# One tile of 128 gathered rows in each octet: by SyncE row by row, not by GpSimd

## The chip, the cores and the metric

One core of a Trainium2 chip runs the whole program. The metric is the device time of one execution in microseconds; the kernel before takes 4004.32 us, the median of 3 runs (4004.1 to 4009.0).

## The reference

A graph network of two layers works on 12500 nodes with 128 features and 200000 edges that are sorted by their target `dst`. Cut to what matters:

```python
h = relu(layernorm(x))
# layer 0
x_edge = h[src] * (edge_attr_6 @ W_rbf.T)
out = zeros.at[dst].add(x_edge)
x = x + silu(out @ W1.T + b1) @ W2.T + b2
# layer 1
h = relu(layernorm(x))
msg = silu(concat(h[src], h[dst], edge_attr_16) @ W1 + b1) @ W2 + b2
agg = segment_sum(msg, dst)
out = x + silu(concat(h, agg) @ W3 + b3) @ W4 + b4 + h
```

In both layers every edge needs one row of 128 floats at the node number `src`.

## The kernel before, in words

**Tiling.** The edges are cut into 196 chunks (`N_CHUNKS`) of 1024 edges, the last of 320. A chunk is 8 tiles (`K`) of 128 edges, one edge to a partition. Four chunks (`RING`) are a group and use the four slots of the ring buffers `gath`, `lhs`, `win_b` and `idst`; eight are an octet, and 24 octets and one last group make a sweep. With this input one sweep is made in each layer. A chunk's targets lie in a window of 112 nodes.

**One chunk.** SyncE loads the chunk's numbers into `idst` (8 columns of `src`, 8 of `dst`) and its edge features into `lhs`, in layer 1 also the window's rows of `b_table` into `win_b` at an address that it reads from `base_i` (`load_chunk`, L398 to L411). GpSimd gathers 8 tiles of rows from `h_table` (layer 0) or `a_table` (layer 1) into `gath`, one indirect DMA for each tile (`gather_group`, L510). TensorE makes the 8 products of the edge features in `ps_pre` (L1114, L1117); VectorE multiplies (layer 0) or adds (layer 1) them to the gathered rows in one operation (`mix`, L916), and builds a one-hot of the targets in the window (L895, L901). In layer 1 ScalarE applies SiLU to the messages (L710). TensorE sums the messages by target (L1134), in layer 1 also the degrees (L1139); ScalarE copies the sums (L600), TensorE projects them (L1149) and VectorE adds them to `acc` (L926).

**Order and waits.** Each engine runs its own stream, written out by hand; a loop over octets holds the eight steps of an octet. SyncE loads chunk c only after the sum of chunk c−4 (`summed`, waited for at L401), and goes on strictly in order. GpSimd waits for the ids of a chunk, TensorE's next products follow its sums of the chunk before. Between the steps lie parts of a node block of the next stage, one block to an octet: SyncE's part is to store two blocks and to load one in layer 0, and to store one and load one in layer 1 (L220, L363). The first 8 chunks of layer 0 are gathered ahead, from x, by a path of their own.

**Waits that count.** A DMA adds 16 to its semaphore when it is done; `gathered_count` tells how far a ring slot's semaphore must have come for chunk c. It assumes 8 gathers to a chunk.

Of the kernel before, what the change touches and what calls it, by code (L numbers as in the profile page):

```python
# [23 lines left out]
I32 = mybir.dt.int32  # L24
ALU = mybir.AluOpType
# [34 lines left out]
assert OCTETS * 2 + 1 == GROUPS and LEFT == 2  # L60
HEAD_LHS, HEAD_IDS = RING * CHUNK, 2 * RING * CHUNK
HEAD_COLS = HEAD_IDS + OCTET * 2 * K
assert TAIL_K * TAIL_ROWS == TAIL and GROUPS * RING == N_CHUNKS and MIN_P * 3 == FULL


def gnn_kernel(nc, x, dst, ids, ids_tail, rbf, rbf_tail, ef, ef_tail, w_rbf_t, w1_t, b1, w2_t, b2,
# [7 lines left out]
    with ExitStack() as ctx:  # L74
# [21 lines left out]
        gath = sb("gath", [P, RING, K, HID])  # L96
        lhs = sb("lhs", [P, RING, CHUNK])
        onehot = sb("onehot", [P, 2, K, WINDOW])
        win_b = sb("win_b", [P, RING, HID])
        idst = sb("idst", [P, RING, 2 * K], I32)  # L100
        rel = sb("rel", [P, 2, K])
# [152 lines left out]
        xh_in = sem("xh_in")  # L254


        summed = sems("summed", 2)
        ids_loaded = [sems(f"ids_loaded{l}_", RING) for l in range(2)]
        feats_loaded = [sems(f"feats_loaded{l}_", RING) for l in range(2)]
# [66 lines left out]

        LAST = "last"

        def number(i):
            return GROUPS - 1 if i is LAST else i  # L330

        def following(i, r):


            if r + 1 < RING:
                return i, r + 1
            return None if i is LAST else (i + 1, 0)

        def apart(layer, i):
# [7 lines left out]
        def gathered_count(layer, q, i, r):  # L347

            if apart(layer, i):
                return 16 * K * (q + 1)  # L350
            return 16 * K * (number(i) - (0 if layer else 2)) + 16 * shape_of(i, r)[0]

        block = ctx.enter_context(nc.Block())

# [2 lines left out]
        def _(sp):  # L357
# [36 lines left out]
            def load_chunk(layer, q, i, r, slot_used=RING):  # L394
# [10 lines left out]
                else:  # L405
# [5 lines left out]
                    sp.dma_start(win_b[0:WINDOW, r, :], b_table[bass.ds(base, WINDOW), :]  # L411
                                 ).then_inc(feats_loaded[1][r], 16)

            def store_first(j):

                sp.wait_ge(a_ready, j + 1)
                store_nodes(sp, a_table, j * BT, BT, a_stage, a_stored)
                sp.wait_ge(xh_ready, done(j + 1))
                store_nodes(sp, xh_table, j * BT, BT, x_block[:, :], xh_stored)
# [16 lines left out]
            def edge_sweeps(layer, store_block, load_next):  # L436

                with sp.Fori(0, n_sweeps) as q:

                    sp.wait_ge(window_ready[layer], q + 1)  # L440
                    sp.sem_inc(waited["sp"], 1)
                    if layer == 0:
                        with sp.If(q > 0):
                            for s in range(OCTET):
                                load_chunk(layer, q, s // RING, s % RING)
                            for r in range(RING):
                                load_chunk(layer, q, 2, r)
                        with sp.If(q < 1):
                            for r in range(RING):
                                load_chunk(layer, q, 2, r, slot_used=OCTET)  # L450
                    else:
                        for s in range(OCTET + RING):
                            load_chunk(layer, q, s // RING, s % RING)
                    for r in range(RING):
                        load_chunk(layer, q, 3, r)
                    with sp.Fori(2, OCTETS) as p:
                        for s in range(OCTET):
                            load_chunk(layer, q, 2 * p + s // RING, s % RING)
                            if s == RING:
# [12 lines left out]
                store_block(BLOCKS - 1)  # L472
# [11 lines left out]
        def _(pool):  # L484
# [18 lines left out]
            def gather_group(layer, table, q, i):  # L503
                for r in range(RING):
                    k, rows = shape_of(i, r)

                    pool.wait_ge(ids_loaded[layer][r], 16 * (q * GROUPS + number(i) + 1))
                    pool.sem_inc(waited["pool"], 1)  # L508
                    for t in range(k):
                        pool.indirect_dma_start(  # L510
                            out=gath[0:rows, r, t, :], out_offset=None, in_=table,
                            in_offset=bass.IndirectOffsetOnAxis(ap=idst[0:rows, r, t:t + 1], axis=0),
                        ).then_inc(gathered_sem(layer, i, r), 16)
# [9 lines left out]
            def edge_sweeps(layer, table):  # L523
                pool.sem_inc(counted_anew[layer], 1)
                if layer == 0:
                    pool.wait_ge(early_ids_loaded, 16)
                    for c in range(RING):
                        gather_early(c)

                    pool.wait_ge(extremes_ready, 4)  # L530
                    for c in range(RING, OCTET):
                        gather_early(c)
                n_sweeps = sweeps(pool)
                if layer == 0:
                    pool.wait_ge(h_stored, H_STORES)
                with pool.Fori(0, n_sweeps) as q:
                    if layer == 0:
                        with pool.If(q > 0):
                            gather_group(layer, table, q, 0)
                            gather_group(layer, table, q, 1)  # L540
                    with pool.Fori(2 if layer == 0 else 0, GROUPS - 1) as i:  # L541
                        gather_group(layer, table, q, i)
                    gather_group(layer, table, q, LAST)
                    for r in range(RING):
                        pool.wait_ge(gathered[layer][r], gathered_count(layer, q, LAST, r))

                    pool.wait_ge(mixed[layer], done((q + 1) * N_CHUNKS))
                    pool.sem_inc(waited["pool"], 1)
                    nc.gpsimd.inc_swdge_sem(gathered[layer], [gathered_count(layer, q, LAST, r) for r in range(RING)],
                                            mode="sub")  # L550
                    pool.sem_inc(counted_anew[layer], 1)
# [7 lines left out]
        def _(act):  # L559
# [160 lines left out]
            with act.Fori(0, n_sweeps) as q:  # L720
                copy_turned(q, 0, 0)
                for s in range(OCTET):
                    step(q, s // RING, s % RING)
                with act.Fori(1, OCTETS) as p:
                    for s in range(OCTET):
                        step(q, 2 * p + s // RING, s % RING)
                        if s == 2:
                            with act.If(early > 0):

                                act.wait_ge(acc_added[1], done(q * N_CHUNKS + OCTET * p + LEAD))  # L730
                                silu_block(p - 1, 1, {})
                with act.If(early > 0):

                    act.wait_ge(acc_added[1], done(q * N_CHUNKS + OCTETS * OCTET - LAST_LEAD))
                    silu_block(BLOCKS - LEFT, 1, {})
                for r in range(RING):
                    step(q, LAST, r)
# [6 lines left out]
        def _(dve):  # L744
# [161 lines left out]
            def mix(layer, q, i, r, early_h=False):  # L906

                k, rows = shape_of(i, r)
                g = q * N_CHUNKS + RING * number(i) + r
                dve.wait_ge(products_ready[layer], g + 1)  # L910
                if early_h:
                    dve.wait_ge(edge_h_ready, g + 1)
                else:
                    dve.wait_ge(gathered_sem(layer, i, r), gathered_count(layer, q, i, r))
                gv = gath_of(RING * i + r) if early_h else gath[0:rows, r, 0:k, :]
                nc.vector.tensor_tensor(gv, gv, ps_pre[0:rows, 0:k, :], ALU.add if layer else ALU.mult  # L916
                                        ).then_inc(mixed[layer], 1)

            def add_window(layer, q, c):
                g = q * N_CHUNKS + c  # L920
# [61 lines left out]
            def edge_sweeps(layer, block_part, parts, last_parts):  # L982
# [19 lines left out]
                with dve.Fori(0, n_sweeps) as q:  # L1002
# [4 lines left out]
                        first_octet(q)  # L1007
                    with dve.Fori(1, OCTETS) as p:
                        for s in range(OCTET):
                            step(q, 2 * p + s // RING, s % RING)  # L1010
# [60 lines left out]
        def _(pe):  # L1071
# [137 lines left out]
            def edge_sweeps(layer, block_part, parts, last_parts):  # L1209
# [18 lines left out]
                with pe.Fori(0, n_sweeps) as q:  # L1228
# [4 lines left out]
                        first_octet(q)  # L1233
                    with pe.Fori(1, OCTETS) as p:
                        for s in range(OCTET):
                            step(q, 2 * p + s // RING, s % RING)
# [75 lines left out]
```

## Time and profile before

| | |
|---|---|
| runs | 4009.0, 4004.32, 4004.1 us; median 4004.32 |
| profiled execution, its own time | 4009.58 us |
| its span | 4007.8 us |
| granted TensorE clock, mean | 0.732 |
| busy: TensorE matmul, VectorE, ScalarE, GpSimd | 74%, 32%, 19%, 74% |

The rows come from that one profiled execution, so sums are made against its own 4009.58 us; it stands 5.3 us above the median. "Busy" leaves out register, branch, semaphore and DMA-issuing instructions: what SyncE does is seen only in its own views, where its instructions carry the name SPq. `FUSED_REGOPS`, `MOVE` and `ALU_OP` are register work, `TENSOR_LOAD` reads numbers from SBUF into registers, `DMA_DIRECT2D` issues a copy; its duration is the issue, not the transfer.

### The profile page before, as it was taken

What the parts mean: (1) busy time and instruction counts of PE and PEld (TensorE: products, weight loads), DVE (VectorE), ACT (ScalarE), POOL (GpSimd) and SP (SyncE); (2) the same over time, 40 slices, a digit from 0 to 9 for tenths busy, and PEclk for the clock granted to TensorE, in tenths of its full rate; (3) what the DMA queues carried; (4) which work ended last, traced back from release to release, by engine and by line L of the source; (5) the groups of instructions that cost most, each with busy time, mean ns of one, the idle gap of its engine ahead of it and who ended that gap; (6) DMA issues with size and microseconds to landing.
All of it is one profiled execution on the core that took longest, in us unless ns stands there. A gap on an engine that the chain in (4) does not pass through costs nothing.

```text
span 4007.8 us, 57198 instructions
## 1 busy us (share of the span) xinstructions
PE 2951.4 (74%) x17879; PEld 2669.6 (67%) x17879; DVE 1283.4 (32%) x2630; ACT 773.5 (19%) x1402; POOL 2957.9 (74%) x3143
## 2 busy tenths in 40 slices
PE   1888877778777788787757777777777677777777
PEld 1777766777776777676756666666666666666666
DVE  5533333333333333333322222222222222222222
ACT  5210110011001100110122222222222222222222
POOL 6577777777777777777757777777777777777776
PEclk9765566565656665656678888888888888888888
DMA  7122222222222222222322222222222222222222
GB/s 190 41 69 74 66 66 69 74 66 66 68 74 66 66 68 74 66 66 69 78 62 67 73 73 71 71 73 73 71 71 73 74 71 71 73 73 71 71 73 68
DMA packets 273041, 290.22 MB, mean 72 GB/s; under 512 B 119044, under 2 KB 217352, under 8 KB 271690
## 3 DMA queue, kind: packets, MB, share of 16 engines
q0 software_dynamic: 100096, 205.00, 20.2%
q1 hardware_dynamic: 158143, 65.59, 6.5%
q10 hardware_dynamic: 14765, 19.20, 1.8%
q8 instruction: 16, 0.26, 0.0%
q14 instruction: 21, 0.16, 0.0%
HBM read 257.47 MB, written 32.06 MB: 72 GB/s over the span
## 4 chain that ended last, share of the span: by engine, by line
POOL 69%; issue 25%; PE 2%; SPq 1%; DVE 1%; ACT 1%; DMA 1%; POOLq 0%; ACTq 0%; DVEq 0%
POOL gath L510 69%; SPq L379 1%; PE psum L1134 1%; PE psum L1114 1%; ACT nodes L578 1%; POOLq L541 0%; PE psum L1180 0%; DMA win_b<-in_m 0%; DVE gath L916 0%; DVE edge_stats L824 0%; DMA xh_table<-x_block 0%; POOLq L508 0%; DVE early_rows L916 0%; PE psum L1157 0%; PE psum L1160 0%
## 5 line engine op out<-in xcount | busy, mean ns | idle before, releaser
L510 POOL DMA_INDIRECT gath<-a_table,idst x1564 | 1477.7, 945 | 511.0 <-issue 476.3
L510 POOL DMA_INDIRECT gath<-h_table,idst x1500 | 1417.2, 945 | 501.7 <-issue 456.2
L1134 PE MATMUL psum<-onehot,gath 128*128 128x112 f32 x6192 | 1237.0, 382 | 397.2 <-DVE gath L916 396.3
L1134 PEld LDWEIGHTS psum<-onehot,gath 128*128 128x128 f32 x6192 | 1168.6, 290 | 431.5 <-DVE gath L916 401.0
L916 DVE TENSOR_TENSOR gath<-gath,psum 128x1024 f32<-128x1024 f32 x388 | 472.6, 1218 | 2574.1 <-DMA gath<-h_table,idst 1089.8
L1094 PE MATMUL psum<-ident_h,onehot 128*112 128x128 bf16 x1564 | 161.8, 263 | 566.9 <-DVE onehot L901 566.6
L1114 PE MATMUL psum<-w_rbf_s,lhs 6*128 6x128 f32 x3064 | 567.7, 355 | 0.0
L1114 PEld LDWEIGHTS psum<-w_rbf_s,lhs 6*128 6x128 f32 x3064 | 520.6, 260 | 33.5 <-issue 27.5
L1094 PEld LDWEIGHTS psum<-ident_h,onehot 128*112 128x112 bf16 x1564 | 134.4, 166 | 596.6 <-issue 596.6
L901 DVE TENSOR_TENSOR onehot<-rel,psum 128x896 f32<-128x896 f32 x392 | 425.0, 1084 | 14.7
L1117 PE MATMUL psum<-win_b,lhs 128*128 128x128 f32 x3128 | 419.0, 289 | 1.1 <-ACT lhs L705 1.1
L600 ACT COPY sums<-psum 128x112 f32<-128x112 f32 x392 | 95.7, 244 | 1641.1 <-PE psum L1134 1641.1
L1117 PEld LDWEIGHTS psum<-win_b,lhs 128*128 128x128 f32 x3128 | 381.7, 199 | 27.0 <-issue 11.3
L710 ACT ACTIVATE gath<-gath 128x1024 f32<-128x1024 f32 x196 | 206.6, 1054 | 765.7 <-DVE gath L916 765.7
L705 ACT CAST lhs<-psum 112x1024 f32<-112x1024 bf16 x196 | 197.8, 1009 | 249.4 <-PE psum L1094 245.3
L599 ACT COPY deg<-psum 1x112 f32<-1x112 f32 x196 | 47.2, 241 | 455.7 <-PE psum L1139 447.1
L1139 PE MATMUL psum<-onehot,ones_h 128*1 128x112 bf16 x1564 | 133.0, 239 | 0.0
L926 DVE TENSOR_TENSOR acc<-acc,psum 128x112 f32 x392 | 104.5, 266 | 55.7 <-PE psum L1149 49.2
L1149 PE MATMUL psum<-sums,w_s 128*128 128x112 f32 x392 | 113.6, 383 | 4.2 <-issue 3.8
L1149 PEld LDWEIGHTS psum<-sums,w_s 128*128 128x128 f32 x392 | 84.5, 260 | 43.1 <-issue 34.3
L1139 PEld LDWEIGHTS psum<-onehot,ones_h 128*1 128x1 bf16 x1564 | 93.4, 93 | 28.8 <-issue 17.0
L895 DVE TENSOR_SCALAR rel<-idst,win_lo 128x8 f32<-128x8 int32 x384 | 91.5, 238 | 6.4 <-DMA idst<-in_ids 5.3
(131 smaller groups left out, 1415.4 us busy)
## 6 DMA issues: line engine op xcount, KB each, us to landing
gath<-a_table,idst POOLq DMA_INDIRECT x1564
gath<-h_table,idst POOLq DMA_INDIRECT x1500
lhs<-in_ef SPq DMA_DIRECT2D x195, 64.0 KB, 2.1
win_b<-b_table SPq DMA_DIRECT2D x196, 56.0 KB, 1.9
idst<-in_ids SPq DMA_DIRECT2D x382, 8.0 KB
nodes<-in_x ACTq DMA_DIRECT2D x5, 1120.0 KB
h_table<-nodes ACTq DMA_DIRECT2D x5, 1120.0 KB
x_block<-in_x SPq DMA_DIRECT2D x25, 224.0 KB
```

Of the source, the lines that this page charges most:

```text
L510: pool.indirect_dma_start(out=gath[0:rows, r, t, :], out_offset=None, in_=table, in_offset=bass.IndirectOffsetOnAxis(ap=idst[0:rows, r, t: ...
L705: nc.scalar.copy(lhs[0:WINDOW, r, 0:k * rows], ps_oht[0:WINDOW, 0:k * rows]).then_inc(turned_copied, 1)
L710: nc.scalar.activation(gath[0:rows, r, 0:k, :], gath[0:rows, r, 0:k, :], ACT.Silu).then_inc(messages_ready, 1)
L901: nc.vector.tensor_tensor(onehot[0:rows, r % 2, 0:k, :], rel[0:rows, r % 2, 0:k].unsqueeze(2).broadcast_to([rows, k, WINDOW]), iota[0:rows ...
L916: nc.vector.tensor_tensor(gv, gv, ps_pre[0:rows, 0:k, :], ALU.add if layer else ALU.mult).then_inc(mixed[layer], 1)
L926: nc.vector.tensor_tensor(av, av, ps_proj, ALU.add).then_inc(acc_added[layer], 1)
L1094: last = nc.tensor.transpose(ps_oht[0:WINDOW, t * rows:(t + 1) * rows], oh[:, t, 1:2 * WINDOW:2], ident_h[0:rows, 0:rows])
L1114: last = nc.tensor.matmul(ps_pre[0:rows, t, :], feats[0:N_RBF, t * rows:(t + 1) * rows], w_rbf_s[:, :], start=True, stop=True)
L1117: last = nc.tensor.matmul(ps_pre[0:rows, t, :], lhs[:, r, t * rows:(t + 1) * rows], win_b[:, r, :], start=True, stop=True)
L1134: last = nc.tensor.matmul(ps_sum, messages[:, t, :], onehot[0:rows, r % 2, t, :], start=(t == 0), stop=(t == k - 1))
L1139: last = nc.tensor.matmul(ps_deg, ones_h[0:rows, :], oh[:, t, 1:2 * WINDOW:2], start=(t == 0), stop=(t == k - 1))
L1149: nc.tensor.matmul(ps_proj, w1_s[:, :], sums[:, :], start=True, stop=True).then_inc(projected[0], 1)
```

## The change

Tile 7 of chunk 4 (`SYNC_CHUNK`) of octets 1 to 23, 128 rows, is no longer gathered by GpSimd. SyncE reads its 128 row numbers into `sync_ids` on one partition at the start of the octet's loads, and behind each of the octet's eight chunk loads reads 16 of them into registers and issues 16 copies of one row each into the new tile `sync_rows`. For octet 1 half of the rows are fetched ahead of group 3. VectorE mixes 7 tiles of that chunk as before, waits for `sync_rows_landed` and mixes the eighth in an operation of its own. GpSimd's loop goes over octets, with 32 and 31 gathers, and the counts are adapted. `load_sync_ids(layer, p)` and `fetch_rows(layer, q, p, s)` are new.

```diff
+SYNC_CHUNK = 4
+SYNC_ROWS = P // OCTET
...
+        sync_rows = sb("sync_rows", [P, HID])
+        sync_ids = sb("sync_ids", [1, P], I32)
...
+            def load_sync_ids(layer, p):
+
+                c = OCTET * p + SYNC_CHUNK
+                sp.dma_start(sync_ids[:, :], ids[bass.ds(c * P, P), K - 1:K].rearrange("p k -> k p"), allow_slow_non_contiguous=True
+                             ).then_inc(sync_ids_loaded[layer], 16)
+
+            def fetch_rows(layer, q, p, s):
+
+                n = q * (OCTETS - 1) + p
+                sp.wait_ge(sync_ids_loaded[layer], 16 * n)
+
+                sp.wait_ge(mixed[layer], done(q * N_CHUNKS + OCTET * (p - 1) + SYNC_CHUNK + 1))
+                sp.sem_inc(waited["sp"], 1)
+                lo = s * SYNC_ROWS
+                _, rows = nc.values_load_multi_w_load_instructions(
+                    sync_ids[0:1, lo:lo + SYNC_ROWS], engines=(mybir.EngineType.SP,), min_val=0, max_val=N_NODES - 1,
+                    skip_runtime_bounds_check_because="node numbers")
+                table = a_table if layer else h_table
+                for e, row in enumerate(rows):
+                    sp.dma_start(sync_rows[lo + e:lo + e + 1, :], table[bass.ds(row, 1), :]
+                                 ).then_inc(sync_rows_landed[layer], 16)
...
+                    load_sync_ids(layer, 1)
+                    if layer:
+                        sp.wait_ge(a_stored, done(32 * BLOCKS))
+                    else:
+                        sp.wait_ge(h_stored, H_STORES)
+                    for r in range(RING):
+                        fetch_rows(layer, q, 1, r)
                     for r in range(RING):
                         load_chunk(layer, q, 3, r)
+                        fetch_rows(layer, q, 1, RING + r)
                     with sp.Fori(2, OCTETS) as p:
+                        load_sync_ids(layer, p)
                         for s in range(OCTET):
-                            load_chunk(layer, q, 2 * p + s // RING, s % RING)
+                            load_chunk(layer, q, group(s, p), s % RING)
+                            fetch_rows(layer, q, p, s)
...
-                    for t in range(k):
+                    for t in range(k - by_sync(i, r)):
                         pool.indirect_dma_start(
...
-                gv = gath_of(RING * i + r) if early_h else gath[0:rows, r, 0:k, :]
-                nc.vector.tensor_tensor(gv, gv, ps_pre[0:rows, 0:k, :], ALU.add if layer else ALU.mult
-                                        ).then_inc(mixed[layer], 1)
+                gathers = k - by_sync(i, r)
+                gv = gath_of(RING * i + r) if early_h else gath[0:rows, r, 0:gathers, :]
+                op = ALU.add if layer else ALU.mult
+                last = nc.vector.tensor_tensor(gv, gv, ps_pre[0:rows, 0:gathers, :], op)
+                if by_sync(i, r):
+                    dve.wait_ge(sync_rows_landed[layer], 16 * P * (q * (OCTETS - 1) + i[0]))
+                    last = nc.vector.tensor_tensor(gath[:, r, K - 1, :], sync_rows[:, :], ps_pre[:, K - 1, :], op)
+                last.then_inc(mixed[layer], 1)
```

`by_sync(i, r)` is 1 for that chunk and 0 for the others.

SyncE, layer 1, one step of the loop over octets. The kernel before:

```order
L398 ISA
L401 ISA [waits summed1]
L401 DMA idst<-in_ids 128x16
L407 ISA
L407 DMA lhs<-in_ef 16x1024
L410 ISA [waits b_stored]
L410 TENSOR_LOAD base_i
L410 ISA x2
L411 ISA
L411 DMA win_b<-b_table 112x128
L398 ISA
```

The same place with the change, from the features on (the lines of the copy before are now L428 to L441):

```order
L437 DMA lhs<-in_ef 16x1024
L440 ISA [waits b_stored]
L440 TENSOR_LOAD base_i
L440 ISA x2
L441 ISA
L441 DMA win_b<-b_table 112x128
L458 TENSOR_LOAD sync_ids [waits sync_ids_loaded1,mixed1]
L463 ISA
L463 DMA sync_rows<-a_table 1x128
L463 ISA
L463 DMA sync_rows<-a_table 1x128
```

The last pair stands there 16 times before the next step's ids. So one load of 16 numbers and 16 pairs of register work and DMA come between two chunk loads, and the wait for the next chunk's `summed1` stands behind them.

VectorE, layer 1, the step that mixes chunk 4 of an octet. The kernel before:

```order
L926 TENSOR_TENSOR acc<-acc,psum 128x112
L914 ISA [waits products_ready1]
L916 TENSOR_TENSOR gath<-gath,psum 128x1024 [waits gathered1_0]
L895 ISA [waits ids_loaded1_1]
L895 TENSOR_SCALAR rel<-idst,win_lo 128x8
```

And with the change:

```order
L997 TENSOR_TENSOR acc<-acc,psum 128x112
L980 REGISTER_ALU [waits products_ready1]
L984 TENSOR_TENSOR gath<-gath,psum 128x896 [waits gathered1_0]
L986 ISA
L987 TENSOR_TENSOR gath<-sync_rows,psum 128x128 [waits sync_rows_landed1]
L961 ISA [waits ids_loaded1_1]
L961 TENSOR_SCALAR rel<-idst,win_lo 128x8
```

The operation of 1024 elements has become one of 896 and one of 128, with a wait of its own between them; what follows on VectorE stands behind it as before.

## Rows read from the trace of the kernel before

**Rows 1.** The chain of work that ended last, shares by engine.
```profile
POOL 69%; issue 25%; PE 2%; SPq 1%; DVE 1%; ACT 1%; DMA 1%; POOLq 0%; ACTq 0%; DVEq 0%
```
**Rows 2.** Timeline of GpSimd, layer 0: start, us, instruction, idle before.
```profile
1004.45 0.94 POOL L510 DMA_INDIRECT gath<-h_table,idst  x1 [0.30 <-issue]
```
**Rows 3.** Busy time by stage, layer 0 and layer 1; behind POOL the granted clock.
```profile
160.00:2010.00 1850.00, 1474.25 (x7128) 1330.62 (x7128) 647.80 (x1396) 194.14 (x403) 1386.99 (x1468) 0.61 0.27 69
2060.00:3990.00 1930.00, 1378.63 (x10276) 1254.35 (x10276) 530.50 (x799) 488.85 (x797) 1459.42 (x1545) 0.84 0.28 72
```
**Rows 4.** SyncE's waits between 400 and 4000 us: total, times, longest.
```profile
SPq L401 <- PE psum L1139: 1382.6, 189, 13.8
SPq L401 <- PE psum L1134: 1326.9, 158, 10.5
```
**Rows 5.** SyncE's instructions by line: duration in ns, min/median/max.
```profile
L401 SPq DMA_DIRECT2D idst<-in_ids x382: 339/351/386, 97.1 to 3955.4; - x191
L369 SPq DMA_DIRECT2D dst_tail<-in_dst x1: 223/223/223, 1.9 to 1.9; - x1
L410 SPq TENSOR_LOAD <-base_i x196: 263/272/454, 2035.3 to 3966.3; - x196
L398 SPq FUSED_REGOPS  x311: 37/101/118, 71.7 to 3916.8; - x156
```
**Rows 6.** Timeline of SyncE's DMA issues, a chunk load in either layer.
```profile
1004.73 0.34 SPq L401 DMA_DIRECT2D idst<-in_ids  x1
1005.26 0.28 SPq L404 DMA_DIRECT2D lhs<-in_rbf  x1
...
2515.81 0.35 SPq L401 DMA_DIRECT2D idst<-in_ids  x1
2517.52 0.32 SPq L411 DMA_DIRECT2D win_b<-b_table  x1
```
**Rows 7.** The same view, block copies of an octet, layer 0.
```profile
1025.96 0.90 SPq L220 DMA_DIRECT2D a_table<-a_block  x2
1026.96 0.97 SPq L220 DMA_DIRECT2D xh_table<-x_block  x2
...
1037.02 0.83 SPq L363 DMA_DIRECT2D x_block<-in_x  x2
```
**Rows 8.** Landing of win_b's copies (line view of L411), and timeline rows of both layers.
```profile
DMA to landing us min/median/max: 1.7/1.9/2.2
1001.97 0.27 DVE L926 TENSOR_TENSOR acc<-acc,psum 128x112 f32 x1
1020.84 3.75 PE L1134 MATMUL psum<-onehot,gath 128*128 128x112 f32 x16 [3.29 <-DVE gath L916]
2509.71 1.06 ACT L710 ACTIVATE gath<-gath 128x1024 f32<-128x1024 f32 x1 [4.59 <-DVE gath L916]
2511.95 3.19 PE L1134 MATMUL psum<-onehot,gath 128*128 128x112 f32 x16
2515.07 0.56 PE L1139 MATMUL psum<-onehot,ones_h 128*1 128x112 bf16 x8
```
**Rows 9.** Timeline: mixes of chunks 12 (both layers), 188 and tail; chunk 12's ids.
```profile
166.07 0.34 SPq L401 DMA_DIRECT2D idst<-in_ids  x1
188.99 1.22 DVE L916 TENSOR_TENSOR gath<-gath,psum 128x1024 f32<-128x1024 f32 x1 [4.33 <-PE psum L1114]
2168.43 1.22 DVE L916 TENSOR_TENSOR gath<-gath,psum 128x1024 f32<-128x1024 f32 x1 [7.03 <-DMA gath<-a_table,idst]
3928.39 1.22 DVE L916 TENSOR_TENSOR gath<-gath,psum 128x1024 f32<-128x1024 f32 x1 [7.59 <-DMA gath<-a_table,idst]
3994.22 0.68 DVE L916 TENSOR_TENSOR gath<-gath,psum 80x512 f32<-80x512 f32 x1 [3.46 <-PE psum L1117]
```
**Rows 10.** A stalled issue at the start, and SyncE's queue: packets, MB, share.
```profile
11.78 7.79 SPq L379 DMA_DIRECT2D m_s<-in_m  x1
q1 hardware_dynamic: 158143, 65.59, 6.5%
```

More of the change, by code:

```diff
@@ L254, in gnn_kernel @@
         xh_in = sem("xh_in")
+        sync_ids_loaded = sems("sync_ids_loaded", 2)
+        sync_rows_landed = sems("sync_rows_landed", 2)
         summed = sems("summed", 2)
@@ L327, in gnn_kernel, with group, by_sync, by_sync_so_far @@
         LAST = "last"
+        def group(s, p):
+            return (p, s // RING)
         def number(i):
+            if isinstance(i, tuple):
+                return 2 * i[0] + i[1]
             return GROUPS - 1 if i is LAST else i
+        def by_sync(i, r):
+            return 1 if isinstance(i, tuple) and i[1] * RING + r == SYNC_CHUNK else 0
+        def by_sync_so_far(i, r):
+            if isinstance(i, int) or r != SYNC_CHUNK % RING:
+                return 0
+            return OCTETS - 1
         def following(i, r):
@@ L350, in gathered_count @@
                 return 16 * K * (q + 1)
-            return 16 * K * (number(i) - (0 if layer else 2)) + 16 * shape_of(i, r)[0]
+            full = 16 * K * (0 if layer else -2) + 16 * shape_of(i, r)[0]
+            if isinstance(i, tuple):
+                skipped = 16 if r == SYNC_CHUNK % RING else 0
+                first = skipped - 16 * (1 if i[1] * RING + r >= SYNC_CHUNK else 0) if skipped else 0
+                return (32 * K - skipped) * i[0] + (full + 16 * K * i[1] + first)
+            return 16 * K * number(i) + full - 16 * by_sync_so_far(i, r)
         block = ctx.enter_context(nc.Block())
@@ L540, in edge_sweeps @@
                             gather_group(layer, table, q, 1)
-                    with pool.Fori(2 if layer == 0 else 0, GROUPS - 1) as i:
-                        gather_group(layer, table, q, i)
+                    if layer:
+                        gather_group(layer, table, q, 0)
+                        gather_group(layer, table, q, 1)
+                    with pool.Fori(1, OCTETS) as p:
+                        gather_group(layer, table, q, (p, 0))
+                        gather_group(layer, table, q, (p, 1))
                     gather_group(layer, table, q, LAST)
@@ L725, in _ @@
                     for s in range(OCTET):
-                        step(q, 2 * p + s // RING, s % RING)
+                        step(q, group(s, p), s % RING)
                         if s == 2:
@@ L1009, in edge_sweeps @@
                         for s in range(OCTET):
-                            step(q, 2 * p + s // RING, s % RING)
+                            step(q, group(s, p), s % RING)
                             if s in parts:
@@ L1235, in edge_sweeps @@
                         for s in range(OCTET):
-                            step(q, 2 * p + s // RING, s % RING)
+                            step(q, group(s, p), s % RING)
                             if s in parts:
```

2 lines of the change are left out of this document (added).

## The prediction

> **What bounds the kernel now.** I read the chain of waits first. It is the list of work that ended last, and 69% of it is one line, GpSimd's row gather at L510 [rows 1]. The rest is mostly "issue", time in which an engine waits for nothing that the profile shows. GpSimd's own instructions come next: 0.94 us of work with 0.30 us of issue ahead of it [rows 2], one after another, so one starts every 1.25 us (the rows round). A chunk has 8 gathers, an octet 64, so an octet takes 64 × 1.25 = 80.0 us in both layers, and 24 octets in two layers are most of the span. The other engines keep up. VectorE's mix waits 7.03 us for the gather's landing in layer 1 [rows 9]. TensorE is busy for 1474 us of 1850 in layer 0 at a granted clock of 0.61 and for 1379 of 1930 in layer 1 at 0.84 [rows 3].
>
> SyncE is the engine that the change loads, so its waits come next. It waits 2709 us for chunk sums between 400 and 4000 us [rows 4]. That stretch has 45 octets of 80 us: **60 us of free time in an octet**, into which 128 fetches must fit.
>
> **What one fetch costs on SyncE.** A DMA with a computed address is three instructions in the trace: register arithmetic, a move and the DMA. From the start of one such DMA to the next is 0.53 us in layer 0, with a DMA of 0.34 in it [rows 6]: 0.19 is the overhead, the two small ones and their gaps. The DMA's own duration depends on its shape: 0.351 for 128 partitions and 0.223 for the only one-partition copy that was not held up [rows 5], 0.32 for 112 rows at a loaded address and 0.28 for 6 partitions [rows 6]. A fetched row is one partition of 512 B, so I take the last: 0.223 + 0.195 = 0.418 us a row (0.19 to 0.2 of overhead), **6.69 us for 16 rows**. The bounds are 0.418 (nothing shorter is seen) and 0.351 + 0.195 = 0.546.
>
> Each 16 rows also need one load of 16 row numbers from SBUF into registers. The trace has only loads of one number, 0.272 us [rows 5]. If all 16 come for the price of one, it is 0.27; if each costs a whole load, 16 × 0.272 = 4.35. What of the 0.272 is paid once? Register arithmetic that touches no memory takes 0.101 at L398 [rows 5]. I leave 0.10 as fixed and charge 0.17 a number, since a plain sequencer that reads one word waits for it: **0.10 + 16 × 0.17 = 2.84 us**. The Trainium skill, page "Runtime: NRT & Kernel Launch", section on instruction fetch mechanics, says that such a load costs about 200 ns a register, even in bulk (it speaks of loads from HBM); by it the load would be 3.2 us, and the whole sum below come to about 5050 us, an estimate. No run here shows a load of several registers.
>
> **The step, the octet.** A chunk load now costs SyncE, in layer 0, 2 × 0.19 + 0.35 + 0.28 and 0.14 for L398 and its gap = 1.16 us; in layer 1 there are 1.71 us from the ids' start to win_b's [rows 6], plus 0.36 to its end and 0.29 around it = 2.36. With 2.84 and 6.69 a step is 10.69 and 11.89 us; eight are **85.5 and 95.1 us**. Block copies add 0.90 + 0.97 + 0.83 and some 0.8 of registers and branches = 3.5 in layer 0; in layer 1, with one store and one load, I take 0.97 + 0.83 + 0.6 = 2.4 [rows 7].
>
> SyncE can't run free across octets. After the last 16 rows of octet p it comes to the ids of chunk 8(p+1), which waits for the sum of chunk 8p+4; that sum needs the row mix, which needs those last rows. So a **closing piece** is added in every octet: landing 1.9 us; VectorE's 128-element operation 0.27 (as L926); in layer 0 the sum 3.75 (clock at half, as after a wait now) and 0.3 of hand-overs = 6.2; in layer 1 1.9 + 0.27 + SiLU 1.06 + sum 3.19 + degrees 0.56 + 0.4 = 7.4 [rows 8]. The small DMA of the row numbers (sync_ids) is issued and lands under that piece.
>
> An octet is then 85.5 + 3.5 + 6.2 = **95.2 us** in layer 0 and 95.1 + 2.4 + 7.4 = **104.9 us** in layer 1, against 80.0 now: 15.2 and 24.9 more. GpSimd's octet falls to 63 × 1.25 = 78.75, and this gain of 1.25 vanishes under SyncE's time: if SyncE were no bound, it would be the whole result. VectorE's split mix is at most the 0.27 us more that stand in the closing piece; the 896-element part runs while the last rows are still on their way.
>
> **The ends.** Octet 1 has no cover. SyncE fetches 64 rows ahead of group 3, four steps of 9.53 = 38.1 us, and 64 more interleaved. In layer 0 it is free from about 122.8 us, has the first 64 at 163.5, loads chunk 12 at 166.07 as now and ends 42.8 later: rows there at 210.8, where chunk 12 is now mixed at 188.99 [rows 9]: +22. In layer 1 it comes free at 2128.2: + 2.5 + 38.1 + 47.6 + 1.9 = 2218.3, against 2168.43 now: +50. Chunk 188 is the last with fetched rows. Behind it three chunks are already gathered; from its mix to the tail's is 65.8 us now [rows 9], and would be about 8.5 + 28 × 1.25 + 2.7 = 46.2: −20 a layer.
>
> **The sum.** 22 octet periods a layer lie between chunk 12 and chunk 188: 22 × 15.2 + 22 × 24.9 = 882. 882 + 72 − 40 = **+914 us**. The profiled execution took 4009.6 us, the median of the runs shown is 5.3 less: 4009.6 + 914 − 5.3 = **4918 us**. Behind SyncE's stall stand ids, features and window loads, and so GpSimd, VectorE's next one-hots, TensorE's sums and ScalarE: all go at SyncE's pace.
>
> **Rivals.** (a) *The 16 numbers come cheap* (under about 1.6 us). At 0.27: layer 0's octet is 8 × 8.12 + 9.7 = 74.7, so GpSimd bounds it at 78.75 (−28 in all); layer 1's is 8 × 9.32 + 9.8 = 84.4 (+97). With starts (+40) and one end (−20): 4093. For it speaks that one instruction does the load; against it, nothing shows overlapped reads.
> (b) *SyncE keeps up and GpSimd's saving is left, faster.* The place is layer 1's octet: 8 × (2.36 + load + rows) + 9.8 must stay under 78.75, so load and 16 rows together under 6.26 us, and in layer 0 under about 7.4. Price: 46 gathers × 1.25 = 57.5 us, 3947. The 60 us of free time [rows 4] speak for it; 128 × 0.418 = 53.5 with eight loads and the closing piece speak against. A DMA would have to be under 0.18 us.
> (c) *Rows dearer than the one-partition copy, or backed up.* At 0.546 a row each step is 2.05 us more, 16.4 an octet: 4918 + 44 × 16.4 + 25 = 5665. Worse still if single-row copies queue behind each other for their landing. At the start one weight copy held SyncE for 7.79 us [rows 10], beside other traffic. But q1's 158143 packets took 6.5% of 16 engines, 26 ns each [rows 10], so 128 rows are 3.4 us of one engine. The Trainium skill ("DMA: Bandwidth & Descriptors", section on why a DMA increments its semaphore by 16) says that a copy runs on as many engines as divide its slowest dimension, a one-row copy on one, the lowest-numbered. By it all rows pass through one engine's queue; no row here shows which engine took a copy. Served one after another at 1.9 us, an octet would be 243 us.
> (d) *The change doesn't do what it says.* The instruction order shows 31 gathers in place of 32 and 16 one-row DMAs a step, so I give this nothing.
>
> **Chances.** SyncE bound with a load of 1.6 to 4.35 us (4450 to 5480): 0.60. (a): 0.22. (c), over 5480: 0.11. (b): 0.05. Within 0.2% by accident between (a) and (b): 0.02. About 0.2% is what a measurement of this kernel tells from no change. At 4.35 with cheap rows the sum is 1468 more, 5473. The range takes in most of (a) and goes to the upper bound of the load: 4150 to 5480. Faster 0.05, same 0.02, slower 0.93.
>
> **What would show it.** Right: the chain is SyncE's lines; SyncE's wait for sums falls from 60 us an octet to about 6 or 7, once an octet, at the ids of its first chunk; VectorE waits for sync_rows once an octet; GpSimd waits for ids in every octet; layer 1's octet is near 105 us, layer 0's near 95; the 16-number load reads about 2.8 us and the row DMA 0.22. Wrong: an octet at 78.75 us with GpSimd still leading the chain (b); a load under 1 us with layer 0 unchanged (a); row DMAs over 0.3 us, or a few of several us each (c).

## The result

The changed kernel takes 4455.8 us (median of 4 runs, 4453.0 to 4459.2) against 4004.2 before in the same comparison: ratio 1.1127, 95% interval 1.1113 to 1.1141. It is **slower by 452 us**, where 914 more had been forecast. The direction and the mechanism were right. The size was not: the increase is a little under half of the forecast one, because the load of 16 row numbers, the largest unknown term, was set at 2.84 us and takes 1.0 to 1.1.

### The profile page after: what moved, and what is told of

Same layout as the page of the kernel before. It is cut to its first block, busy times and chain, and to the rows that moved or that the text cites. A ratio compares the mean times of both kernels' runs of the same rounds, so it can differ in the third digit from the quotient of the medians.

```text
span 4453.0 us, 75794 instructions
## 1 busy us (share of the span) xinstructions
PE 2797.7 (63%) x17879; PEld 2521.8 (57%) x17879; DVE 1291.4 (29%) x2676; ACT 774.0 (17%) x1402; POOL 2914.8 (65%) x3097
## 3 DMA queue, kind: packets, MB, share of 16 engines
q1 hardware_dynamic: 176543, 68.66, 6.2%
## 4 chain that ended last, share of the span: by engine, by line
SPq 61%; issue 23%; PE 9%; DVE 3%; DMA 2%; POOL 1%; ACT 1%; DVEq 0%; ACTq 0%; POOLq 0%
SPq L463 37%; SPq L458 8%; PE psum L1205 6%; SPq L431 3%; SPq L440 3%; SPq L437 2%; SPq L441 2%; SPq L434 1%; SPq L224 1%; POOL gath L572 1%; PE psum L1185 1%; SPq L393 1%; SPq L409 1%; DVE onehot L967 1%; DMA sync_rows<-h_table 1%
## 5 line engine op out<-in xcount | busy, mean ns | idle before, releaser
L572 POOL DMA_INDIRECT gath<-a_table,idst x1541 | 1453.8, 943 | 902.9 <-DMA idst<-in_ids 463.3
L572 POOL DMA_INDIRECT gath<-h_table,idst x1477 | 1397.9, 946 | 589.0 <-issue 436.3
L1205 PE MATMUL psum<-onehot,gath 128*128 128x112 f32 x6192 | 1161.6, 365 | 556.7 <-DVE gath L987 421.0
L1205 PEld LDWEIGHTS psum<-onehot,gath 128*128 128x128 f32 x6192 | 1089.7, 273 | 592.5 <-DVE gath L987 427.2
L984 DVE TENSOR_TENSOR gath<-gath,psum 128x1024 f32<-128x1024 f32 (+1 forms) x388 | 466.7, 1203 | 1924.5 <-PE psum L1188 1043.7
L1165 PE MATMUL psum<-ident_h,onehot 128*112 128x128 bf16 x1564 | 135.2, 235 | 1007.8 <-DVE onehot L967 1007.8
L1165 PEld LDWEIGHTS psum<-ident_h,onehot 128*112 128x112 bf16 x1564 | 111.8, 142 | 1038.1 <-issue 1038.0
L1185 PE MATMUL psum<-w_rbf_s,lhs 6*128 6x128 f32 x3064 | 529.3, 338 | 0.0
L1185 PEld LDWEIGHTS psum<-w_rbf_s,lhs 6*128 6x128 f32 x3064 | 484.4, 244 | 30.6 <-issue 21.3
L1188 PEld LDWEIGHTS psum<-win_b,lhs 128*128 128x128 f32 x3128 | 381.4, 199 | 28.7 <-issue 14.9
L987 DVE TENSOR_TENSOR gath<-sync_rows,psum 128x128 f32<-128x128 f32 x46 | 13.2, 288 | 1081.4 <-DMA sync_rows<-a_table 614.5
```

Of the source, the lines that this page charges most:

```text
L572: pool.indirect_dma_start(out=gath[0:rows, r, t, :], out_offset=None, in_=table, in_offset=bass.IndirectOffsetOnAxis(ap=idst[0:rows, r, t: ...
L984: last = nc.vector.tensor_tensor(gv, gv, ps_pre[0:rows, 0:gathers, :], op)
L1165: last = nc.tensor.transpose(ps_oht[0:WINDOW, t * rows:(t + 1) * rows], oh[:, t, 1:2 * WINDOW:2], ident_h[0:rows, 0:rows])
L1185: last = nc.tensor.matmul(ps_pre[0:rows, t, :], feats[0:N_RBF, t * rows:(t + 1) * rows], w_rbf_s[:, :], start=True, stop=True)
L1188: last = nc.tensor.matmul(ps_pre[0:rows, t, :], lhs[:, r, t * rows:(t + 1) * rows], win_b[:, r, :], start=True, stop=True)
L1205: last = nc.tensor.matmul(ps_sum, messages[:, t, :], onehot[0:rows, r % 2, t, :], start=(t == 0), stop=(t == k - 1))
```

## The profile after

The chain of the page, by engine and by line:

```profile
SPq 61%; issue 23%; PE 9%; DVE 3%; DMA 2%; POOL 1%; ACT 1%; DVEq 0%; ACTq 0%; POOLq 0%
SPq L463 37%; SPq L458 8%; PE psum L1205 6%; SPq L431 3%; SPq L440 3%; SPq L437 2%; SPq L441 2%; SPq L434 1%; SPq L224 1%; POOL gath L572 1%; PE psum L1185 1%; SPq L393 1%; SPq L409 1%; DVE onehot L967 1%; DMA sync_rows<-h_table 1%
```

GpSimd had 69% of it [rows 1] and has 1%. SyncE has 61%, first of all the row copies (L463), then the loads of row numbers (L458). The page's groups show GpSimd with less work and more waiting, and VectorE's new wait:

```profile
L572 POOL DMA_INDIRECT gath<-a_table,idst x1541 | 1453.8, 943 | 902.9 <-DMA idst<-in_ids 463.3
L987 DVE TENSOR_TENSOR gath<-sync_rows,psum 128x128 f32<-128x128 f32 x46 | 13.2, 288 | 1081.4 <-DMA sync_rows<-a_table 614.5
```

The 23 gathers taken away in layer 1 bring nothing: GpSimd now waits 463 us for the ids of its chunks. SyncE's own waits for chunk sums, which were 2709 us before [rows 4], are 229.5 from 400 to 4400 us, some 5 us an octet:

```profile
SPq L431 <- PE psum L1210: 175.0, 32, 13.3
SPq L431 <- PE psum L1205: 54.5, 23, 7.9
```

SyncE's durations, by line (min/median/max in ns):

```profile
L463 SPq DMA_DIRECT2D sync_rows<-a_table x2944: 219/228/298, 2212.4 to 4381.2; - x197
L458 SPq TENSOR_LOAD <-sync_ids x368: 972/1132/1778, 126.0 to 4373.5; - x184
L440 SPq TENSOR_LOAD <-base_i x196: 271/449/475, 2117.6 to 4415.5; - x196
```

The row's DMA was put at 223 ns, from a single copy [rows 5]; it is 228. The 16-number load was put at 2840 and is 1132 (978 in layer 1, 1143 in layer 0). And a term that nobody had asked about moved: the load of `base_i` took 272 [rows 5] and takes 449. The trace of before held a hint in its maximum of 454: 151 of the 196 loads took 0.26 to 0.29 us, and 45, all with block copies between them and the load before, 0.43 or more.

SyncE's timeline over the end of an octet in layer 1:

```profile
3121.36 0.36 SPq L431 DMA_DIRECT2D idst<-in_ids  x1
3121.92 0.34 SPq L437 DMA_DIRECT2D lhs<-in_ef  x1
3123.30 0.33 SPq L441 DMA_DIRECT2D win_b<-b_table  x1
3124.91 6.46 SPq L463 DMA_DIRECT2D sync_rows<-a_table  x16
3131.73 0.36 SPq L431 DMA_DIRECT2D idst<-in_ids  x1
3132.28 0.32 SPq L437 DMA_DIRECT2D lhs<-in_ef  x1
3133.63 0.32 SPq L441 DMA_DIRECT2D win_b<-b_table  x1
3135.23 6.84 SPq L463 DMA_DIRECT2D sync_rows<-a_table  x16
3145.31 0.63 SPq L447 DMA_DIRECT2D sync_ids<-in_ids  x1
3150.44 0.37 SPq L431 DMA_DIRECT2D idst<-in_ids  x1
```

A step from ids to ids is 10.37 us (11.89 forecast). The last rows are issued at 3142.07, the next ids at 3150.44: the hand-over is 8.4 us (7.4 forecast). The first 4.1 of it are SyncE's own work, 2.8 of them a gap behind the branch at the loop's end (3142.26 to 3145.03); only the rest is a wait. What fills it, from the other engines' timelines:

```profile
3115.57 1.09 DVE L984 TENSOR_TENSOR gath<-gath,psum 128x896 f32<-128x896 f32 x1 [6.55 <-PE psum L1188]
3143.13 0.29 DVE L987 TENSOR_TENSOR gath<-sync_rows,psum 128x128 f32<-128x128 f32 x1 [26.47 <-DMA sync_rows<-a_table]
3143.45 1.06 ACT L776 ACTIVATE gath<-gath 128x1024 f32<-128x1024 f32 x1 [29.74 <-DVE gath L987]
3145.69 3.70 PE L1205 MATMUL psum<-onehot,gath 128*128 128x112 f32 x16
3149.32 0.91 PE L1210 MATMUL psum<-onehot,ones_h 128*1 128x112 bf16 x8
```

The seven gathered tiles are mixed at 3115.6, and VectorE then waits 26 us for the rows. They land 1.1 us behind the last issue (1.9 forecast); row mix, SiLU, sum and degrees follow, and their end lets SyncE load the ids. TensorE comes out of that wait at half its clock, 1.2 GHz (granted 0.50 from 3144.0 to 3150.2; 16 matmuls in 3.70 us, degrees in 0.91 against 0.56 [rows 8]).

**The octet.** From the first row mix to the last there are 22 octets a layer. VectorE's row mixes, by layer (count, ns, first and last start):

```profile
L987 DVE TENSOR_TENSOR gath<-sync_rows,psum x23: 286/288/290, 201.0 to 2029.0; 128x128 f32<-128x128 f32 x23
L987 DVE TENSOR_TENSOR gath<-sync_rows,psum x23: 286/288/289, 2284.2 to 4383.0; 128x128 f32<-128x128 f32 x23
```

(2029.0 − 201.0) / 22 = **83.1 us** and (4383.0 − 2284.2) / 22 = **95.4 us**. Before, the mixes of chunks 12 and 188 are 80.0 us an octet apart in layer 1 [rows 9] and 79.6 in layer 0. The spans differ by 445 us: layer 0's start 12, its octets 78, its end −6, layer 1's start 32, its octets 339, its end −9. Three quarters of the loss are layer 1, whose step is longer by the window's load.

## The experiments

Spans of the profiled executions, and octets worked out as above (for the kernel with all tiles gathered too from the issues of sync_ids). Two runs each were made of the kernels with rows fetched first and with fixed rows, four with SyncE and ScalarE; the others are single runs:

| kernel | span us | octet, layer 0 | octet, layer 1 |
|---|---|---|---|
| before | 4007.8 | 79.6 | 80.0 |
| the change | 4453.0 | 83.1 | 95.4 |
| four loads of 4 | 4881.3 | 92.9 | 104.4 |
| all tiles gathered too | 4303.6 | 82.2 | 91.3 |
| rows fetched first | 4343.3 | 81.9 | 91.3 |
| fixed rows | 3949.3 | 78.0 | 78.5 |
| 16 loads of one | 5793.2 | 112.9 | 124.1 |
| first, loop written out | 4116.9 | 78.0 | 84.9 |
| SyncE and ScalarE | 3956.9 | 78.5 | 78.7 |
| four loads ahead | 4545.6 | 85.4 | 97.3 |
| loop written out only | 4285.2 | 79.7 | 91.2 |

### Is SyncE's issue time the cause? Rows at fixed addresses

```diff
-                _, rows = nc.values_load_multi_w_load_instructions(
-                    sync_ids[0:1, lo:lo + SYNC_ROWS], engines=(mybir.EngineType.SP,), min_val=0, max_val=N_NODES - 1,
-                    skip_runtime_bounds_check_because="node numbers")
                 table = a_table if layer else h_table
-                for e, row in enumerate(rows):
-                    sp.dma_start(sync_rows[lo + e:lo + e + 1, :], table[bass.ds(row, 1), :]
+                for e in range(SYNC_ROWS):
+                    sp.dma_start(sync_rows[lo + e:lo + e + 1, :], table[97 * (lo + e):97 * (lo + e) + 1, :]
```

> The 128 copies of one row each read fixed rows of the table (97 times the partition), so no row numbers are read into registers and no address is worked out; the computation of that tile is left out by this. Copies, their shape, landing and waits are the same. Theory S: a row costs SyncE 0.27 us, a step 5.6 and 7.0, so SyncE is no bound; GpSimd's 78.75 us an octet are left and the saving shows: 46 gathers of 1.25 us, about 3950. Rival L (one-row copies land one after another): still 4300 or more.

3950.4 us, ratio 0.9869 (0.984 to 0.9897) to the kernel before. The same number of copies, 5888, land and are waited for, and the whole loss is gone, with a saving in its place. The chain is GpSimd's again:

```profile
POOL 66%; issue 23%; PE 5%; SPq 2%; DVE 1%; DMA 1%; ACT 1%; POOLq 0%; DVEq 0%; ACTq 0%
```

So the landing and the transfer of one-row copies do not set the time. What went is SyncE's loads of row numbers and its address work, and with them the length of its loop: the gap behind the branch is 0.25 us here. The copies read the same 128 rows each time, so the run says nothing of how rows at changing addresses land; the changed kernel itself does, 1.1 us behind the last issue. One gather in 64 less is worth some 52 us (41 to 64 by the interval), where 57.5 were worked out.

### Work or hand-over? The tile gathered as well, and rows fetched first

All eight tiles by GpSimd again, rows fetched and not read:

```diff
-            return 1 if isinstance(i, tuple) and i[1] * RING + r == SYNC_CHUNK else 0
+            return 0
...
-            return OCTETS - 1
+            return 0
...
-                skipped = 16 if r == SYNC_CHUNK % RING else 0
+                skipped = 0
...
+                if s == 0 and not isinstance(p, int):
+                    sp.wait_ge(sync_rows_landed[layer], 16 * P * (n - 1))
+                    sp.sem_inc(waited["sp"], 1)
```

> GpSimd gathers all 8 tiles again and VectorE mixes them in one operation; SyncE still fetches the 128 rows of each octet, and nobody reads them. So the hand-over (landing, row mix, sum, next ids) is gone and SyncE's work is left. Theory S: layer 0 81 to 82 us an octet (77.5 of steps, 2.8 of a gap at the loop's branch, ids' load), layer 1 about 91.5; in all about 4320. Rival L (landing and VectorE's wait are what costs): GpSimd's 80 us in both layers, about 4010.

```diff
+                if ids_next:
+                    load_sync_ids(layer, p + 1)
...
-                    with sp.Fori(2, OCTETS) as p:
-                        load_sync_ids(layer, p)
...
                         for s in range(OCTET):
+                            fetch_rows(layer, q, p, s, ids_next=(more and s == OCTET - 1))
                             load_chunk(layer, q, group(s, p), s % RING)
-                            fetch_rows(layer, q, p, s)
```

> In each step the 16 rows are fetched ahead of the chunk's loads and not behind them, and the next octet's row numbers are asked for ahead of the last 16 rows. SyncE's first fetch of an octet then needs the row mix only, not the sum behind it. Theory S: the hand-over falls from 5.7 and 8.4 us to the 2.8 us of the loop's branch: layer 0 80.3 us an octet, layer 1 89.9, in all about 4255. Rival L: no better than the changed kernel. Rival G (chunk loads that come 8 us later starve GpSimd): slower than 4453.

The first came as theory S said: 4305.5 us, octets of 82.2 and 91.3. The second, 4345.1 (ratio 1.0855, 1.0823 to 1.0886), has the same octets, 81.9 and 91.3, though 1.5 us above those expected, and 90 us above the time expected; what the 1.5 us are was not tried. Two ways to take the hand-over away leave the same number, SyncE's bare work. The hand-over therefore costs 1 us of 83.1 and 4 of 95.4 net; the rest of it is the gap at the loop's branch and the issue of the row numbers, which SyncE has to pass in any case (below). The work is what decides.

### What does a load of row numbers cost?

Four loads of 4 numbers, each ahead of its 4 copies:

```diff
-                _, rows = nc.values_load_multi_w_load_instructions(
-                    sync_ids[0:1, lo:lo + SYNC_ROWS], engines=(mybir.EngineType.SP,), min_val=0, max_val=N_NODES - 1,
-                    skip_runtime_bounds_check_because="node numbers")
...
+                for at in range(lo, lo + SYNC_ROWS, 4):
+                    _, rows = nc.values_load_multi_w_load_instructions(
+                        sync_ids[0:1, at:at + 4], engines=(mybir.EngineType.SP,), min_val=0, max_val=N_NODES - 1,
+                        skip_runtime_bounds_check_because="node numbers")
+                    for e, row in enumerate(rows):
+                        sp.dma_start(sync_rows[at + e:at + e + 1, :], table[bass.ds(row, 1), :]
+                                     ).then_inc(sync_rows_landed[layer], 16)
```

> The 16 row numbers of a step are read by four loads of 4 numbers, not by one of 16; the copies are the same. Theory S (SyncE's own issue time, plus the hand-over at the end of an octet, sets the octet): one number costs 0.272 us, 16 cost 1.13, so 0.057 for each further one; a load of 4 should take 0.44 us, four 1.77, 0.64 more a step, 5.1 more an octet. 44 octet periods and the starts: about 240 us over the changed kernel, 4690. Rival C (a load costs about 1 us whatever it reads): 3 us more a step, about 5500. Rival L (the landing of one-row copies, all on one queue, sets the octet): no change, 4453.

Measured 4883.1 us, 427 more than the changed kernel and not 240: theory S priced the loads too low. Its line (min/median/max):

```profile
L460 SPq TENSOR_LOAD <-sync_ids x1472: 299/554/1158, 125.0 to 4807.6; - x184
```

The expected 0.44 us is neither the smallest nor the common value. So the loads were put all ahead of the 16 copies, which stay as they are:

```diff
-                _, rows = nc.values_load_multi_w_load_instructions(
-                    sync_ids[0:1, lo:lo + SYNC_ROWS], engines=(mybir.EngineType.SP,), min_val=0, max_val=N_NODES - 1,
-                    skip_runtime_bounds_check_because="node numbers")
...
+                rows = []
+                for at in range(lo, lo + SYNC_ROWS, 4):
+                    rows += nc.values_load_multi_w_load_instructions(
+                        sync_ids[0:1, at:at + 4], engines=(mybir.EngineType.SP,), min_val=0, max_val=N_NODES - 1,
+                        skip_runtime_bounds_check_because="node numbers")[1]
                 for e, row in enumerate(rows):
                     sp.dma_start(sync_rows[lo + e:lo + e + 1, :], table[bass.ds(row, 1), :]
```

> As the kernel with four loads of 4 numbers (4881 us of span), but all four stand ahead of the 16 copies. There three of four loads stood right behind a one-row copy and took 0.556 us, the first one 0.304 in layer 1. Theory P (the place costs: a load behind other SyncE work takes 0.16 to 0.25 more): four loads take 4 x 0.30, in layer 0 0.16 more for the first, so 0.25 more a step than one load of 16, about 2 us an octet, in all about 4545. Rival Q (a load of 4 costs 0.556 wherever it stands but at the start): 4880.

```profile
L461 SPq TENSOR_LOAD <-sync_ids x1472: 292/296/643, 127.5 to 4466.8; - x184
```

4547.4 us, theory P's number. A load of 4 takes 0.30 us right behind another load and 0.55 behind four one-row copies. It isn't that any copy makes the next load dear: in layer 1 the first load of a step has one copy, win_b's, between it and the load of `base_i`, and takes 0.30 in both kernels. Sixteen loads of one number, ahead of the copies too:

```diff
-                _, rows = nc.values_load_multi_w_load_instructions(
-                    sync_ids[0:1, lo:lo + SYNC_ROWS], engines=(mybir.EngineType.SP,), min_val=0, max_val=N_NODES - 1,
-                    skip_runtime_bounds_check_because="node numbers")
+                rows = [nc.values_load_multi_w_load_instructions(
+                    sync_ids[0:1, at:at + 1], engines=(mybir.EngineType.SP,), min_val=0, max_val=N_NODES - 1,
+                    skip_runtime_bounds_check_because="node numbers")[1][0] for at in range(lo, lo + SYNC_ROWS)]
```

> The 16 row numbers of a step are read by 16 loads of one number each, all ahead of the copies. It measures the bound that the prediction set by the one-number load. Theory W (a load has a fixed part of about 0.08 us and 0.056 a number; the 0.27 us of the kernel before's one-number load is mostly its computed address): 16 loads take 2.2 to 2.4 us, 1.2 to 1.3 more a step, about 10 us an octet, in all about 4930. Rival B (one number always costs 0.27): 4.3 us, 26 an octet, about 5640.

```profile
L458 SPq TENSOR_LOAD <-sync_ids x5888: 260/268/877, 126.6 to 5715.0; - x197
```

5795.0 us, 155 above the 5640 of rival B: theory W, a fixed 0.08 us and 0.056 a number, falls. A load of one number costs 0.27 us at a fixed address as well, so the computed address of `base_i` was not what made it dear. The prices are 0.268 for 1 and 0.296 for 4 back to back, and 0.98 for 16 in layer 1, where only win_b's copy stands between it and the load before: from 4 to 16 it is 0.057 a number, from 1 to 4 only 0.01. What lies behind this bend was not tried.

### The gap at the end of the loop

SyncE's loop over octets written out, in the kernel that fetches first and in the changed one:

```diff
-                    with sp.Fori(2, OCTETS - 1) as p:
+                    for p in range(2, OCTETS - 1):
                         octet(p, True)
```

> As the kernel that fetches first (4343 us of span), with SyncE's loop over octets written out: no branch back, the octet's number a constant. Theory F (the 2.8 us gap at the loop's end is the branch back to instructions that must be read again): the gap goes, layer 0 about 79 us an octet, layer 1 about 88.3, in all about 4215. Rival N (the gap is something else at the octet's end): 4343.

4118.7 us, well under the 4215 of theory F: layer 1's octet falls by 6.3 us. At the end of an octet, 4.8 us between win_b's copy and the first row have become 1.75. Fetching first, and the same written out:

```profile
3088.59 0.32 SPq L441 DMA_DIRECT2D win_b<-b_table  x1
3093.39 6.47 SPq L466 DMA_DIRECT2D sync_rows<-a_table  x16
```

```profile
3028.11 0.33 SPq L441 DMA_DIRECT2D win_b<-b_table  x1
3029.86 6.46 SPq L466 DMA_DIRECT2D sync_rows<-a_table  x16
```

The gap behind the branch is 2.5 of the 6.3 us (2.4 to 2.7 in layer 1). With the octet's number a constant the address work of every chunk load goes too, 55 of 543 instructions an octet; its ids and features start 0.41 us apart and no longer 0.56. Layer 0 is at GpSimd's pace again.

```diff
-                    with sp.Fori(2, OCTETS) as p:
+                    for p in range(2, OCTETS):
                         load_sync_ids(layer, p)
```

> The changed kernel, rows behind the chunk's loads as there, with SyncE's loop over octets written out. The kernel that fetches first lost 3.9 and 6.3 us an octet by that (layer 0, layer 1), 2.8 of them the gap at the branch. Theory H (in the changed kernel the branch gap lies under the hand-over and costs nothing): only 1.1 and 3.5 are saved, 22 octets each, in all about 4350. Rival I (the gap adds to the hand-over): 3.9 and 6.3 saved, about 4230.

4287.0 us, between the two. Layer 1 bears out theory H: 4.2 us saved, not 6.3. In layer 0 3.4 are saved and not 1.1; the 3.9 from which that 1.1 was worked out had been cut off by GpSimd's pace, so the expectation was wrong there and layer 0 doesn't tell the two apart. In its timeline the row numbers are asked for 0.1 us behind the last row, where the changed kernel takes 3.2 (3142.07 to 3145.31), and the next ids come 8.2 us behind as before: the gap did lie under the hand-over. SyncE's waits say the same: from 2300 to 4200 us it waits 154.4 us for sums (21 times), in the changed kernel 83.0 (20 times). What the branch no longer takes, it waits.

```profile
3020.73 6.46 SPq L463 DMA_DIRECT2D sync_rows<-a_table  x16
3027.24 0.59 SPq L447 DMA_DIRECT2D sync_ids<-in_ids  x1
3035.44 0.37 SPq L431 DMA_DIRECT2D idst<-in_ids  x1
```

### A version that beats both

SyncE alone has no room for 128 rows in layer 1: even with its loop written out the octet is 84.9 us, over GpSimd's 78.75. ScalarE, busy for 19% of the span before, issues on a queue of its own. The fetched tile is that of chunk 7; SyncE fetches 80 rows in the steps 3 to 7, ScalarE 48 in the steps 0 to 5, so both are done ahead of the mix, and VectorE never waits for the rows.

```diff
-SYNC_CHUNK = 4
-SYNC_ROWS = P // OCTET
+SYNC_CHUNK = 7
+SYNC_ROWS, SYNC_PARTS = 16, 5
+ACT_ROWS, ACT_PARTS = 8, 6
...
+                            if s >= OCTET - SYNC_PARTS:
+                                fetch_rows(layer, q, p, s - (OCTET - SYNC_PARTS))
...
+            def fetch_act_rows(layer, q, p, s):
+                if s >= ACT_PARTS:
+                    return
...
+                act.wait_ge(act_ids_loaded[layer], 16 * (q * (OCTETS - 1) + p))
+                act.wait_ge(mixed[layer], done(q * N_CHUNKS + OCTET * p))
...
+                _, rows = nc.values_load_multi_w_load_instructions(
+                    act_ids[0:1, lo:lo + ACT_ROWS], engines=(mybir.EngineType.Activation,), min_val=0, max_val=N_NODES - 1,
+                    skip_runtime_bounds_check_because="node numbers")
+                table = a_table if layer else h_table
+                for e, row in enumerate(rows):
+                    at = SYNC_ALL + lo + e
+                    act.dma_start(sync_rows[at:at + 1, :], table[bass.ds(row, 1), :]
+                                  ).then_inc(act_rows_landed[layer], 16)
```

> The fetched tile is that of chunk 7 of an octet; SyncE fetches 80 of its rows in five steps and ScalarE 48 in six, 8 behind each copy of sums, by its own queue. SyncE's work is then about 8 x 2.5 + 5 x 7.8 = 59 us an octet in layer 1, ScalarE's 6 x 4 = 24 more. Theory S: both stay under GpSimd's 78.75 us and nothing waits for the rows; the saving of 46 gathers is left, about 3950. Rival A (ScalarE's 4 us ahead of the next SiLU lengthen the chain of a chunk past 10 us in layer 1): 3990 to 4100.

**3957.3 us, ratio 0.9865 (0.9848 to 0.9881)** to the kernel before: faster by 1.35%, under 2% but clear of the noise. GpSimd is the bound again, at its 63 gathers. The later chunk and the second queue came in together; what each is worth was not tried. The page's chain:

```profile
POOL 63%; issue 24%; SPq 5%; PE 4%; DVE 1%; DMA 1%; ACT 1%; POOLq 0%; DVEq 0%; ACTq 0%
```

ScalarE's timeline in layer 1, at one of its fetches of 8 rows:

```profile
3002.48 1.06 ACT L808 ACTIVATE gath<-gath 128x1024 f32<-128x1024 f32 x1 [3.57 <-issue]
...
3008.70 3.21 ACTq L761 DMA_DIRECT2D sync_rows<-a_table  x8
3012.03 1.06 ACT L808 ACTIVATE gath<-gath 128x1024 f32<-128x1024 f32 x1 [3.92 <-DVE gath L1019]
```

The eight rows are issued by 3011.91 and SiLU starts at 3012.03: such a fetch, and the one ahead of the SiLU at 3002.48, whose idle time ended by issue, can hold up a SiLU by a little, but GpSimd, at 63% of the chain, sets the pace.

## Why the prediction was off

- **The bound and the mechanism: right.** GpSimd's gathers bound the kernel, a gather was worth 1.25 us, and SyncE's issue time took its place. Fixed rows and the two-queue kernel show both.
- **The row's price: right.** 0.418 us forecast; 16 rows take 6.45, so (6.45 − 0.23) / 15 = 0.415. They land 1.1 us behind the last issue without a backlog, so rival (c) fell.
- **The load of 16 numbers: the step that failed.** It was taken as 0.10 + 16 × 0.17 = 2.84 us, "since a plain sequencer that reads one word waits for it". It is 0.98 in layer 1 and 1.14 in layer 0. The one-number load of 0.27 us is nearly all paid once, and further numbers in it cost 0.01 to 0.06 each, not 0.17. That is 14.9 and 13.6 us too much an octet, 627 us in 44 octets. By the condition that the text gave, a load under 1.6 us, it was rival (a) that came true, which had a chance of 0.22, though not with its octets: layer 0 is not at GpSimd's 78.75 us but at 83.1. That 4455.8 us lies just inside the main case's 4450 to 5480 is luck: the terms below, too low, make up for a load that is outside the 1.6 to 4.35 us of that case. The Trainium skill's figure in "Runtime: NRT & Kernel Launch", section on instruction fetch mechanics, some 200 ns a register for loads from HBM, doesn't hold for these loads from SBUF: 0.98 / 16 = 0.061 us a register in layer 1, 1.14 / 16 = 0.071 in layer 0.
- **The other terms: too low, and so the error looks smaller than it was.** With the measured load the same sum gives 4918 − 627 − 22 for the starts = 4269, 187 under the result. In layer 1's octet the load of `base_i` costs 0.18 more a step (1.4), five short gaps of 0.36 in SyncE's stream 1.8 (16 rows take 6.46 or, with one gap in them, 6.84), the block copies 0.8 and the hand-over 1.0 more: 104.9 − 14.9 + 5.0 = 95.0, measured 95.4. The trace of before does not show the gaps: its loop has 129 instructions an octet in layer 1, the changed kernel's 535. One reading was off without weight: win_b's issue was taken as 0.36 us, where rows 6 have 0.32.
- **The hand-over: right in size, misjudged in effect.** 8.4 us for 7.4, 5.5 for 6.2. But only some 4 us of it in layer 1 and 1.5 in layer 0 are a wait, where 6 or 7 were forecast; the rest is the gap at the branch and the issue of the row numbers. So its removal brings only 1 and 4 us.
- **The starts and ends.** +12 and +32 at the starts (+22 and +50 forecast), −6 and −9 at the ends (−40 for both). The starts follow the load's price: 4 steps and 8.

## What to carry to other kernels

An issue queue with three quarters of its time free is not a free engine: count every instruction that a moved step issues on it, address work and register loads included, and compare with the free time of one period before making the change. Read many numbers with one load: sixteen in one cost 1 us, one at a time 4.3. And where the order of an engine puts a wait behind the moved work, put the work where its result is needed last, and split it over two queues; here the two together turned 11% slower into 1.35% faster.

## What the runs showed of the hardware

A TENSOR_LOAD of SyncE depends on what ran before it: 4 numbers took 0.30 us behind another load, also with one copy between, and 0.55 behind four one-row copies; the load of `base_i` went from 0.27 to 0.45 when 16 row copies came between it and the load before; 16 numbers took 0.98 with one copy between (layer 1) and 1.14 with 16 and more (layer 0). Why copies make the next load dearer stays open.

A one-row copy comes out as two packets. SyncE's queue has 176543 packets, 18400 more than before [rows 10], and 5888 of these are of 512 bytes. That is 2 for each of 5888 rows and 144 for each of the 46 copies of row numbers, one for each of 128 numbers and 16 more. The two-queue kernel bears it out with 11776 more: 2 for each of 3680 rows and 80 + 16 for each of the 46.

A long loop body costs SyncE time: at the loop's end there are 2.4 to 3.0 us between the branch and the next instruction, and within the body four or five gaps of 0.36 us. An octet runs 483 instructions of SyncE there in layer 0 and 535 in layer 1. The two-queue kernel stands between: with 333 an octet in layer 0 the time behind the branch is 0.23 us, with 385 in layer 1 it is 2.5. The page's queue of instruction reads:

```profile
q14 instruction: 307, 2.51, 0.2%
```

It had 21 packets before and has 27 with fixed rows, whose loop is short again, 283 in the kernel that fetches first, and 186 in the same with its loop written out, where the gap at the branch is gone:

```profile
q14 instruction: 186, 1.52, 0.1%
```

So the gap goes with reading instructions again at the branch. The gaps of 0.36 us stay in the written-out loop, some four an octet; that they are reads too was not tried. The Trainium skill, "Runtime: NRT & Kernel Launch", section on instruction fetch mechanics, says the same: a taken branch to instructions outside the two blocks that the engine holds stalls it until they are read. The trace agrees, with 2.8 us.
